# Attention projections as three passes over rounded halves, weights split on chip in each layer

**Profile.** The page is one execution under the profiler, slowest core; times in us unless marked ns, Lnnn a source line. Parts: engine busy times, 40 slices in busy tenths (PEclk is TensorE's granted clock), DMA queues, the critical chain, the costliest instruction groups (busy, mean ns, idle before and its releaser), DMA issues.

```text
span 1714.5 us, 74063 instructions
## 1 busy us (share of the span) xinstructions
PE 1656.5 (97%) x31420; PEld 1205.2 (70%) x31420; DVE 1384.6 (81%) x2661; ACT 1080.0 (63%) x1943; POOL 1188.9 (69%) x1163
## 2 busy tenths in 40 slices
PE   5889999999999999999999999999999999999995
PEld 2357777777777777777777777777777777777774
DVE  4688888888888888888888888888888888888853
ACT  3256666666666666666666666666666666666662
POOL 0477677677767777777777777677777767777741
PEclk9799999999999999999999999999999999999998
DMA  3132223333223323222323322332322333322222
GB/s 108 25 95 67 66 69 78 88 81 75 66 67 82 88 64 89 69 66 67 98 70 76 82 65 66 90 80 75 77 70 68 78 90 78 77 65 70 66 57 77
DMA packets 109735, 127.86 MB, mean 75 GB/s; under 512 B 52064, under 2 KB 55648, under 8 KB 109152
## 3 DMA queue, kind: packets, MB, share of 16 engines
q1 hardware_dynamic: 109408, 123.13, 28.5%
HBM read 20.27 MB, written 2.10 MB: 13 GB/s over the span
## 4 chain that ended last, share of the span: by engine, by line
PE 94%; DVE 3%; ACT 1%; issue 1%; DMA 1%; SPq 0%; POOL 0%; DVEq 0%; POOLq 0%; ACTq 0%
PE QKb L476 22%; PE O L599 12%; PE F L504 10%; PE VTb L517 9%; PE S L476 9%; PE S L534 9%; PE S L572 5%; PE F L623 4%; PE F L635 4%; PE F L636 4%; PE S L527 2%; DVE t L830 1%; PE F L564 1%; PE F L555 1%; DMA cst<-in_consts 0%
## 5 line engine op out<-in xcount | busy, mean ns | idle before, releaser
L975 POOL TENSOR_TENSOR t<-t 128x512 f32<-128x512 f32 x384 | 488.7, 1273 | 205.5 <-DVE t L830 197.5
L830 DVE TENSOR_TENSOR t<-QKb,table 128x1024 f32<-128x1024 f32 x384 | 468.3, 1220 | 127.3 <-ACT sq L675 126.5
L969 POOL TENSOR_TENSOR t<-t,rn 128x512 f32<-128x512 f32 x384 | 400.4, 1043 | 133.4 <-DVE rn L870 133.4
L476 PE MATMUL QKb<-wq_sb,x_sh 128*128 128x512 f32 x768 | 422.9, 633 | 11.5 <-DVE t L830 10.9
L675 ACT ACTIVATE sq<-QKb 128x512 f32<-128x512 f32 x384 | 230.3, 600 | 311.8 <-PE QKb L476 311.8
L960 POOL TENSOR_TENSOR E<-E,rs 128x512 f32<-128x512 f32 x192 | 200.3, 1043 | 112.3 <-DVE rs L886 112.3
L504 PEld LDWEIGHTS F<-wo_sb,OT 128*128 128x128 f32 x1536 | 200.8, 191 | 87.9 <-issue 87.5
L517 PEld LDWEIGHTS VTb<-cst,t 128*128 128x128 f32 x1536 | 185.9, 141 | 104.7 <-issue 100.5
L875 DVE TENSOR_REDUCE ss<-sq 128x16 f32<-128x1024 f32 x192 | 231.8, 1208 | 0.0
L517 PE MATMUL VTb<-cst,t 128*128 128x128 f32 x1536 | 230.8, 273 | 0.5 <-POOL t L969 0.5
L599 PEld LDWEIGHTS O<-PT,V 64*64 64x64 f32 x12288 | 198.5, 134 | 42.4 <-issue 41.5
(11 more groups left out here) (136 smaller groups left out, 2178.8 us busy)
## 6 DMA issues: line engine op xcount, KB each, us to landing
V<-v_tok SPq DMA_DIRECT2D x1440, 64.0 KB, 2.0
wq_sb<-in_wqkv SPq DMA_DIRECT2D x36, 256.0 KB, 3.4
wo_sb<-in_wo SPq DMA_DIRECT2D x6, 512.0 KB, 5.3
xs<-xm SPq DMA_DIRECT2D x48, 64.0 KB
xs<-xm SPq DMA_DIRECT2D x48, 63.5 KB
w_sb<-in_w SPq DMA_DIRECT2D x6, 341.0 KB, 3.5
w_sb<-in_w SPq DMA_DIRECT2D x6, 192.0 KB, 2.9
y_spill<-OT SPq DMA_DIRECT2D x1, 1024.0 KB, 4.1
```

The source lines that it names most:

```text
L476: return pe.matmul(out_, x_sh[:, pr, P * tile:P * (tile + 1)], wq_sb[:, col:col + 512], start=True, stop=True)
L830: dve.tensor_tensor(t12[:, v, :, :].rearrange("p c (h d) -> p c h d", h=8), QK_ps.rearrange("p (h d) -> p h d", h=8).unsqueeze(1) .to_broa ...
L969: pool.tensor_tensor(w, w, rn[:, vv // 4, 8 * (vv % 4):8 * (vv % 4 + 1)].unsqueeze(2) .to_broadcast([P, 8, DH]), ALU.mult).then_inc(qk_nor ...
L975: pool.tensor_tensor(w, w, t12[:, v, 1, :].rearrange("p (h c d) -> p h c d", h=8, c=2)[:, :, ::-1, :], ALU.add).then_inc(add_done, 1)
```

**Starting point.**

| | us |
|---|---|
| median of 3 runs | 1715.78 (1715.0 to 1719.25) |
| profiled execution, its own time | 1716.32 |
| its span | 1714.5 |
| TensorE busy | 1656.5 (97%) |
| VectorE busy | 1384.6 (81%) |
| GpSimd busy | 1188.9 (69%) |
| ScalarE busy | 1080.0 (63%) |

**Task.**

```python
def attn_layer(x, Wqkv, qs, ksc, Wo):
    qkv = x @ Wqkv                       # (8, 256, 128) @ (128, 3072), float32
    q, k, v = jnp.split(qkv, 3, -1)      # 16 heads of 64
    ...
    q = l2norm(q) * qs
    k = l2norm(k) * ksc
    q = q * cos * scale + rotate_half(q) * sin * scale
    k = k * cos * inv + rotate_half(k) * sin * inv
    out = local_attention(q, k, v)       # windows of 32 queries, 64 keys
    out = out.transpose(0, 2, 1, 3).reshape(b, n, INNER)
    return out @ Wo

for i in range(DEPTH):                   # DEPTH = 6
    x = attn_layer(shift_tokens(x), Wqkv[i], q_scale[i], k_scale[i], Wo[i]) + x
    x = ffn_layer(shift_tokens(x), ln_g[i], ln_b[i], W1[i], b1[i], W2[i], b2[i]) + x
```

**Change tried.** The weights of the projection no longer go straight from HBM to the matmul. A block of 512 columns lands in one of two buffers (w_raw), ScalarE copies it to w_hi, whose type is rounded float32 (F32R), and GpSimd writes the difference to w_lo. The shifted input is treated alike: ScalarE writes x_hi, VectorE writes x_lo. A projection is three matmuls into the same bank: hi times hi, x_hi times w_lo, x_lo times w_hi. To make room in SBUF, Q has one copy instead of two, and the second half of t12 has 4 buffers instead of 8. V units are ordered by head half first, then by token tile. The next step's input is transposed at slot 4 instead of 6, and within a slot some stages stand in another order on each engine.

```diff
-F_WO, F_MID, F_SH, F_ST, F_NM, F_XT, F_AFF = 21, 24, 24, 27, 27, 29, 29
+F_WO, F_MID, F_SH, F_ST, F_NM, F_XT, F_AFF = 21, 24, 24, 27, 28, 29, 29
-TX = 6
+TX = 4
+W_ISSUE = [3, 4, 7, 8, L_V + 5, L_V + 7]
+ROUND, SPLIT = 2, 2
...
-        wq_sb = sb("wq_sb", [P, 3 * INNER])
+        w_raw = sb("w_raw", [P, 2, 512])
+        w_hi = sb("w_hi", [P, 3 * INNER], F32R)
+        w_lo = sb("w_lo", [P, 3 * INNER], F32R)
...
-        x_sh = sb("x_sh", [P, 2, N])
+        x_hi = sb("x_hi", [P, 2, N], F32R)
+        x_lo = sb("x_lo", [P, 2, N], F32R)
-        t12 = sb("t12", [P, 8, 2, 512])
+        t12 = sb("t12", [P, 12, 512])
-        QT = sb("QT", [P, 2, HP, N])
+        QT = sb("QT", [P, 1, HP, N])
...
# SyncE
+            def load_block(l, c):
+                col = W_COLS[c]
+                wait(sp, lo_done[(c - 2) % 6], l + (c > 1))
+                sp.dma_start(w_raw[:, c % 2, :], wqkv[l, :, col:col + 512]).then_inc(in_w[c], 16)
...
# TensorE
             def project(out_, pr, tile, col):
-                return pe.matmul(out_, x_sh[:, pr, P * tile:P * (tile + 1)], wq_sb[:, col:col + 512],
-                                 start=True, stop=True)
+                hi, lo = x_hi[:, pr, P * tile:P * (tile + 1)], x_lo[:, pr, P * tile:P * (tile + 1)]
+                pe.matmul(out_, hi, w_hi[:, col:col + 512], start=True, stop=False)
+                pe.matmul(out_, hi, w_lo[:, col:col + 512], start=False, stop=False)
+                return pe.matmul(out_, lo, w_hi[:, col:col + 512], start=False, stop=True)
...
-                        project(V_ps, pr, c // 2, V_COLS[c % 2]).then_inc(v_ready, 1)
+                        project(V_ps, pr, c % 2, V_COLS[c // 2]).then_inc(v_ready, 1)
...
# ScalarE
+            def round_weights(l, c):
+                wait(act, in_w[c], 16 * (l + 1))
+                col = W_COLS[c]
+                act.copy(w_hi[:, col:col + 512], w_raw[:, c % 2, :]).then_inc(hi_done[c], 1)
...
             def stage(src, par):
-                act.copy(x_sh[0:64, par, :], src[0:64, :]).then_inc(x_staged, 1)
-                act.copy(x_sh[64:P, par, 1:N], src[64:P, 0:N - 1]).then_inc(x_staged, 1)
+                act.copy(x_hi[0:64, par, :], src[0:64, :]).then_inc(x_staged, 1)
+                act.copy(x_hi[64:P, par, 1:N], src[64:P, 0:N - 1]).then_inc(x_staged, 1)
...
-                            wait(act, s_ready, (st - 2) * QPS + 2 * (half + 1))
+                            wait(act, s_ready, (st - 1) * QPS + 2 * (half + 1))
...
# VectorE
+            def stage_low(src, par, done):
+                wait(dve, x_staged, done + 2)
+                dve.tensor_tensor(x_lo[0:64, par, :], src[0:64, :], x_hi[0:64, par, :].bitcast(F32),
+                                  ALU.subtract).then_inc(x_low, 1)
+                dve.tensor_tensor(x_lo[64:P, par, 1:N], src[64:P, 0:N - 1], x_hi[64:P, par, 1:N].bitcast(F32),
+                                  ALU.subtract).then_inc(x_low, 1)
...
# GpSimd
+            def split_weights(l, c):
+                wait(pool, hi_done[c], l + 1)
+                col = W_COLS[c]
+                pool.tensor_tensor(w_lo[:, col:col + 512], w_raw[:, c % 2, :],
+                                   w_hi[:, col:col + 512].bitcast(F32), ALU.subtract).then_inc(lo_done[c], 1)
```

More of the change, by code:

```diff
@@ L118, in staged, with splits @@
     return 2 * (min(s + (v - TX) // SLOTS + 1, STEPS - 1) + 1)
+def splits(s, v, b_, after):
+    if not LEAD <= s < LEAD + (DEPTH - 1) * B:
+        return []
+    l = (s + 1) // B if b_ == B - 1 else s // B
+    slot = ((b_ + 1) % B) * SLOTS + v
+    return [(l, c) for c in range(6) if slot == W_ISSUE[c] + after]
 def upto(count, most):
@@ L211, in gated_mix_kernel @@
         o_tok = V[:, 0, 4:8, :].rearrange("p a b -> p (a b)").rearrange("p (t d) -> p t d", d=D)
-        xf = QT[:, 1, :, :].rearrange("p a b -> p (a b)")
+        xf = QT[:, 0, :, :].rearrange("p a b -> p (a b)")
         U = V[:, 1, 0:4, :].rearrange("p a b -> p (a b)")
@@ L242, in gated_mix_kernel @@
         in_wo, in_w1, in_w2, in_prm = sem("in_wo"), sem("in_w1"), sem("in_w2"), sem("in_prm")
-        in_qk = [sem(f"in_qk{c}") for c in range(4)]
-        in_v = [sem(f"in_v{c}") for c in range(2)]
+        in_w = [sem(f"in_wp{c}") for c in range(6)]
+        hi_done, lo_done = ([sem(f"{n}_done{c}") for c in range(6)] for n in ("hi", "lo"))
+        x_low = sem("x_low")
         set_pool, set_dve = sem("set_pool"), sem("set_dve")
@@ L281, in gated_mix_kernel @@
         V_COLS = [2 * INNER + 512 * c for c in range(2)]
+        W_COLS = QK_COLS + V_COLS
         def v_moves(tile):
@@ L290, in moved @@
         def moved(st, c):
-            return st * len(v_moves(c // 2)) * 16
+            return st * len(v_moves(c % 2)) * 16
         def newton_count(st, half):
@@ L326, in _ @@
             sp.dma_start(scales[:, :, :], qk_scales[0]).then_inc(in_scl, 16)
[L327 to L330, removed]
+            def load_block(l, c):
+                col = W_COLS[c]
+                wait(sp, lo_done[(c - 2) % 6], l + (c > 1))
+                sp.dma_start(w_raw[:, c % 2, :], wqkv[l, :, col:col + 512]).then_inc(in_w[c], 16)
+            for c in range(2):
+                load_block(0, c)
             sp.dma_start(wo_sb[:, :, :], wo[0]).then_inc(in_wo, 16)
@@ L334, in _ @@
             sp.dma_start(prm[:, 0, :], params[0]).then_inc(in_prm, 16)
+            for c in range(2, 6):
+                load_block(0, c)
             def load_layer(s, v, b_):
@@ L339, in load_layer @@
                 slot = ((b_ + 1) % B) * SLOTS + v
-                for c, col in enumerate(QK_COLS):
+                for c in range(4):
                     unit_ = 4 * (c // 2) + 2 + c % 2
-                    if slot == unit_ + 1:
+                    if slot == W_ISSUE[c]:
                         wait(sp, qk_ready, last * SLOTS + unit_ + 1)
[L344 to L352, removed]
+                        load_block(l, c)
+                for c in range(2):
+                    if slot == W_ISSUE[4 + c]:
+                        wait(sp, v_ready, last * (SLOTS // 2) + 2 * c + 2)
+                        load_block(l, 4 + c)
                 if slot == 1:
@@ L394, in step @@
                         c = vv // 2
-                        tile, head = c // 2, c % 2
+                        tile, head = c % 2, c // 2
                         if vv == 0:
@@ L484, in step @@
                         if v == 0:
-                            wait(pe, x_staged, 2 * (s + 1))
+                            wait(pe, x_low, 2 * (s + 1))
                         if b_ == 0 and tile == 0:
-                            wait(pe, in_qk[2 * half + kind], 16 * (s // B + 1))
+                            wait(pe, lo_done[2 * half + kind], s // B + 1)
                         wait(pe, t12_done, g)
@@ L516, in step @@
                         for i in range(4):
-                            mm = pe.transpose(VT_ps[:, P * i:P * (i + 1)], t12[:, vv, 0, P * i:P * (i + 1)], ident)
+                            mm = pe.transpose(VT_ps[:, P * i:P * (i + 1)], t12[:, vv, P * i:P * (i + 1)], ident)
                         mm.then_inc(tr_ready, 1)
@@ L534, in step @@
                                     mm = pe.matmul(S2[WIN * w:WIN * (w + 1), p, KEYS * ct:KEYS * (ct + 1)],
-                                                   QT[64 * p:64 * (p + 1), pr, hp, tok:tok + WIN],
+                                                   QT[64 * p:64 * (p + 1), 0, hp, tok:tok + WIN],
                                                    KT[64 * p:64 * (p + 1), pr, hp, tok:tok + KEYS],
@@ L542, in step @@
                         c = vv // 2
-                        if vv < 4 and pr == 0:
-                            wait(pe, in_v[c], 16 * (st // B + 1))
+                        if c % 2 == 0 and st % B == 0:
+                            wait(pe, lo_done[4 + c // 2], st // B + 1)
                         wait(pe, v_evac, v_units(st, vv, 0) - 1)
                         wait(pe, sub_done, s_units(s, v))
-                        project(V_ps, pr, c // 2, V_COLS[c % 2]).then_inc(v_ready, 1)
-                    if v == TX and live(s + 1, STEPS):
-                        wait(pe, ff_final, s + 2 - B)
-                        wait(pe, ff_final, begun(s, v, F_W2))
-                        wait(pe, xn_done, begun(s, v, F_XT))
-                        for t in range(NT):
-                            mm = pe.transpose(BANK_TX[:, P * t:P * (t + 1)], xt[:, (s + 1) % B, t, :], ident)
-                        mm.then_inc(tx_ready, 1)
[L558 to L562, removed]
-                        for t in range(NT):
-                            mm = pe.transpose(BANK_XT[:, P * t:P * (t + 1)], xn[:, t, :], ident)
-                        mm.then_inc(xnT_ready, 1)
+                        project(V_ps, pr, c % 2, V_COLS[c // 2]).then_inc(v_ready, 1)
                     a, k, st, pr = quad(s, par, v, L_PT)
@@ L573, in step @@
                         mm.then_inc(pt_ready, 1)
+                    if v == TX and live(s + 1, STEPS):
```

(137 more changed lines are left out.)

2 lines of the change are left out of this document (1 added, 1 removed).

**After the run.** New time over old: 0.9661, so faster.

The changed kernel takes 1658.2 us (median of 4 runs, 1655.4 to 1658.94), the kernel before 1715.39 us on the same chip: a ratio of 0.9661, with a 95% interval of 0.9649 to 0.9673, or about 57 us less.

A forecast was written before the change was run, and what follows sets the result against it. The prediction took TensorE to bound the kernel where the change acts. 120 us saved over 48 steps, less 25 to 30 us given back, made about 94 us net: 1622 us, between 1580 and 1695.

The forecast's parts named there:

- TensorE bounds it, so a saving shows at once, until VectorE's 28.0 us a step takes over: Batch step of 33.3 us: TensorE savings shorten it directly, down to VectorE's 28.0 us, or 28.9 with two added subtractions.
- three passes take 0.68 us against 0.90, 2.5 us a step, 120 us in all: Projection on TensorE: three rounded matmuls at 0.21 to 0.25 us each save 0.2 us, twelve times a step, 48 steps.
- VectorE in program order will make TensorE wait, 0.5 us a step: At the one QKb bank: VectorE, 94% busy in program order, makes TensorE wait now and then, 0.5 us a step.
- GpSimd and ScalarE have room for the split weights: Each layer: six copies of 0.6 us and six subtractions of 1.27 us fit on ScalarE and GpSimd.
- some us for the rounding at the start: Program start: rounding costs some us, counted within the 25 to 30 us given back.
- the single Q should cost nothing: Q buffer: one copy is read four slots before it is overwritten, so no cost was expected.
- The rival: Projection: rounded matmul streams columns twice, three take 1.28 us instead of 0.85, ending near 1960 us; slower given 0.09.

**Why the prediction was right in direction and too large in size.**

The kernel became 57 us faster (1715.4 to 1658.2 us), where 94 us were predicted (1622 us, in a range of 1580 to 1695).

**The main cause** is TensorE's time for the projection. The kernel before was bound by TensorE (busy 33.33 us of each 33.34 us step), and three rounded passes take it less time than one float32 matmul: its work in a step fell to 31.40 us, the step to 31.74 us. With the passes alone turned back into one float32 matmul, all else as changed, the kernel took 1725.75 us and the step 33.34 us again. The passes therefore bring 67.5 us, and the rest of the change costs 9.8 us: 6 of it at five changes of layer, 1.2 us each, and 2.5 at the start.

**Step "TensorE bounds it, so a saving shows at once, until VectorE's 28.0 us a step takes over": right, with the limit put too low.** Of the 1.93 us of work saved in a step 1.60 came back as time, and with the two VectorE subtractions of each step left out the step stayed at 31.73 us. They were priced at 0.85 us a step and take 0.79 (0.36 and 0.43). VectorE's busy time is not the point where it takes over, though: with one pass fewer the step stood at 30.88 us with VectorE busy for 28.51 of it.

**Step "three passes take 0.68 us against 0.90, 2.5 us a step, 120 us in all": mis-sized, and the largest part of the miss.** A rounded pass of 512 columns takes 0.23 us start to start behind another, about half of a float32 record's 0.43 us (two in 0.87) and within the 0.21 to 0.25 us assumed. But the first of three takes 0.32 to 0.34 us, so three take 0.78 to 0.80 us. With the work ahead counted in, a projection saves 0.15 to 0.17 us: 1.9 us a step, 48 times about 93 us. The estimate set 0.90 us for the float32 matmul, read from its start to that of the next work, against a bare spacing for the three passes, and left out what a group pays on entry. By bare spacing on both sides (0.87 less three times 0.23) the saving is 0.18 us, most of the way to what was measured. The Trainium skill, in FP8 and Floating Point Precision, section TensorE Precision Notes, gives true float32 four passes through the array. By that rule three passes should save a quarter. The trace comes near: 0.87 to 0.90 us is 3.8 to 3.9 times 0.23 us, and the measured saving of 0.15 to 0.17 us is under a fifth.

**Step "VectorE in program order will make TensorE wait, 0.5 us a step": right in kind, a little high, and at another place.** TensorE idles 0.34 us a step, about 16 us in all. It does so ahead of the attention output's matmul, which shares a PSUM bank with the reciprocal root, and not at QKb, the one bank of the Q/K projections. It is no matter of VectorE's total: with 0.69 us less of it the 0.34 us stayed. What sets it is not shown: with the root's scratch moved out of that bank the wait went, but the step grew to 32.08 us and the kernel to 1684.6 us, as VectorE's operations on the scratch became slower and TensorE waited for VectorE elsewhere.

**Step "GpSimd and ScalarE have room for the split weights": wrong.** By the average they had (GpSimd was busy 295 of 400 us). But the six subtractions fall within eleven of a layer's 64 slots, and GpSimd stood 3.1 us in its order for a rounded block before the third. A change of layer cost 0.8 us before and 3.8 us after, five times 3.0 or about 15 us. Without those subtractions it cost 1.1 us and the kernel took 1649.76 us, 8.4 us less by the medians and 12.4 us by the spans of the profiled runs. The prediction had no term for this.

**Step "some us for the rounding at the start": right.** The first projection of the program starts at 41.58 us where it started at 38.82, after a wait for the low part of the input: 2.8 us.

**Step "the single Q should cost nothing": the runs agree**, as far as they go. With the float32 matmul put back the step was 33.34 us, as with two copies, and a wait of TensorE that leads to the single Q does not show. It was not tried by itself.

The sum by what was measured: 93 less 16, less 15, less 3 is 59 us, against 57 by the medians and 58.8 by the spans of the profiled runs. Of the 37 us by which the forecast was too large, 27 are the passes (93 for 120) and 8 the costs (34 for 26).

**The rival,** a rounded pass that streams its columns twice, was put at about 248 us more; the 0.23 us between records rule it out. Its 0.85 us for the float32 matmul is not the 0.90 us of the main sum; against 0.90 the same 1.28 us gives about 219 us.

**What stands behind the gain.** With one of the three passes left out, 2.8 us a step of TensorE's time, the step fell only to 30.88 us and the kernel to 1613.0 us. TensorE then waits mostly for VectorE. So passes as cheap as predicted, which would have taken less than that away, could have brought no more than 0.86 us a step beyond what was reached.

**What to carry to other kernels.**

Price a group of short matmuls by group, from the start of the work ahead of it to the start of the work behind it, and not by the spacing within it: here about a quarter of the expected saving was lost between the two readings. A helper task that comes in a burst (six blocks once a layer) has to be placed where its engine's order has room, and its inputs have to be ready when its turn comes; an engine's average says nothing of that. When the bounding engine is relieved, measure how far behind the next bound lies by taking away more of the same work, before putting effort into making it cheaper still.

**What the runs showed of the hardware.**

- A float32 matmul of 512 columns took 0.86 to 0.96 us start to start. A rounded one took 0.23 us behind another of its group and 0.31 to 0.34 us as the first, at a granted clock of 1.00 (2.4 GHz), with its 190 ns weight load under the pass ahead.
- A small VectorE operation from SBUF to SBUF (128x32) took 0.17 us with GpSimd idle and 0.79 us while GpSimd's 1.28 us addition ran, ending 0.04 us after it; on average 434 ns, against 183 ns with its result in PSUM, where it took 0.18 us whether GpSimd was busy or not. The Trainium skill, in SBUF — State Buffer, section SBUF: two separate sides, says that the port pair which VectorE and GpSimd share "is an **exclusive lock**, not a bandwidth split", held for a whole instruction by whichever engine started first. The trace agrees: all 33 slow ones of this operation end 0.03 to 0.05 us after an operation of GpSimd. Moving two scratch rows of 32 numbers a partition from PSUM to SBUF, with the waits that this let go, cost 26 us.
- A busy share can hide short waits. With the middle pass left out, 12 records of 0.23 us, TensorE's busy time in a step fell by 1.94 us only (31.40 to 29.46), and not by 2.8. So some 0.8 us of new waiting seems to be counted as busy, under the modelled ends of the matmuls ahead; this is worked out, not measured.
